# Edge-count scatters of a graph kernel: GpSimd's edge loop written out with constant columns, and a lag of scatters behind gathers that grows from six to twelve groups

## The edit

GpSimd's loop becomes a plain list of 98 groups with constant columns: gathers read `dst_i` and scatters read `cidx_all` and `cnt_all` directly, DVE's staging copies and the `settled` semaphore steps go, and waits are on constants. `scattered(g)` says how many groups of scatters are issued by the end of group g: none in groups 0 to 6, then 86 spread over groups 7 to 97, with five groups among these that have gathers only; the last twelve come after the last gather. The wait for the cleared matrix moves from group 4 to group 6. SyncE's `feed` follows the same count, starts without waiting for the cleared matrix, and issues the 16 loads of the attention layers' weights after `feed(8)` instead of ahead of `feed(4)`.

```diff
--- before.py
+++ after.py
@@ -62,7 +62,8 @@
 FILTERED_AT = 5
 FEATURES_AT = 3
 EDGES_AT = 1
-LOCKED = True
+LAST_BEHIND = 12
+WEIGHTS_BEHIND = 8
 NF = len(FETCHED)
 KB = 112
 HI = 5
@@ -72,8 +73,17 @@
 BY_VECTOR = ()
 BY_SCALAR = (0, 1, 2, 3, 4)
 EARLY_SLOTS = 11
-BEHIND = 4
+BEHIND = 6
+FED_EARLY = 4
 EARLIER = 2 * ROUND * EP
+
+
+def scattered(g):
+    return max(0, g + 1 - BEHIND) * (NG - LAST_BEHIND) // (NG - BEHIND)
+
+
+assert all(0 <= scattered(g) - scattered(g - 1) <= 1 for g in range(1, NG)) and scattered(NG - 1) == NG - LAST_BEHIND
+
 SPLIT = P // 16 * 16
 BIG = 1e30
 FLOOR = -1e20
@@ -228,9 +238,6 @@
         los = [staged[:, u * G:(u + 1) * G] for u in range(2)]
         hi_is = [staged[:, (2 + u * HI) * G:(2 + u * HI + HI) * G].rearrange("p (k s) -> p k s", k=HI) for u in range(2)]
         hi_k = col(HI * G).rearrange("p (k s) -> p k s", k=HI)
-        dcur = [col(G).bitcast(i32) for _ in range(2)]
-        cidx = [col(G).bitcast(i32) for _ in range(2)]
-        cnt = [col(G) for _ in range(2)]
         trash_i = col(ROUND).bitcast(i32)
         trash = col(ROUND)
         hi_now = col(HI * NF).rearrange("p (k f) -> p k f", k=HI)
@@ -431,31 +438,35 @@
                 load_targets(sp, u, u)
             for a in range(EARLY_FILLS, FILLS):
                 clear(a)
-            for l, (wq, bq, wk, bk, wv, bv, ws, bs) in enumerate(layers):
-                for w, dest in ((wq, wq_(l)), (wk, wk_(l)), (wv, wv_(l)), (ws, ws_(l))):
-                    sp.dma_start(dest, w).then_inc(sem("layer_weights"), 16)
-                for b, i in ((bq, 12 + l), (bk, 14 + l)):
-                    sp.dma_start(BC[:, i:i + 1], b.rearrange("(f o) -> f o", o=1)).then_inc(sem("layer_weights"), 16)
-                sp.dma_start(BR[:, 128 * l:128 * l + 128], bv.rearrange("(o f) -> o f", o=1).to_broadcast([128, 128])).then_inc(sem("layer_weights"), 16)
-            sp.dma_start(BC[F:128, 16:17], layers[0][7].rearrange("(f o) -> f o", o=1)).then_inc(sem("layer_weights"), 16)
-            sp.dma_start(BR[:, 256:320], layers[1][7].rearrange("(o f) -> o f", o=1).to_broadcast([128, F])).then_inc(sem("layer_weights"), 16)
+            def load_layers():
+
+                for l, (wq, bq, wk, bk, wv, bv, ws, bs) in enumerate(layers):
+                    for w, dest in ((wq, wq_(l)), (wk, wk_(l)), (wv, wv_(l)), (ws, ws_(l))):
+                        sp.dma_start(dest, w).then_inc(sem("layer_weights"), 16)
+                    for b, i in ((bq, 12 + l), (bk, 14 + l)):
+                        sp.dma_start(BC[:, i:i + 1], b.rearrange("(f o) -> f o", o=1)).then_inc(sem("layer_weights"), 16)
+                    sp.dma_start(BR[:, 128 * l:128 * l + 128], bv.rearrange("(o f) -> o f", o=1).to_broadcast([128, 128])).then_inc(sem("layer_weights"), 16)
+                sp.dma_start(BC[F:128, 16:17], layers[0][7].rearrange("(f o) -> f o", o=1)).then_inc(sem("layer_weights"), 16)
+                sp.dma_start(BR[:, 256:320], layers[1][7].rearrange("(o f) -> o f", o=1).to_broadcast([128, F])).then_inc(sem("layer_weights"), 16)
 
             def feed(q, u):
 
-                if LOCKED and q > BEHIND:
-                    sp.wait_ge(sem("count_added"), 16 * G * (q - BEHIND))
+                landed = 16 * G * scattered(q - 1)
+                if landed:
+                    sp.wait_ge(sem("count_added"), landed)
                 sp.wait_ge(sem("target_matched"), NF * q)
                 load_targets(sp, q + 1, 1 - u)
                 sp.wait_ge(sem("fT_copied"), q)
                 load_features(sp, q + 1, 1 - u)
-                if LOCKED:
-                    sp.wait_ge(sem("count_added"), 16 * G * (q - BEHIND) + 16 * ROUND)
+                if scattered(q) > scattered(q - 1):
+                    sp.wait_ge(sem("count_added"), landed + 16 * ROUND)
                 sp.wait_ge(sem("matched"), G * q)
                 load_keys(sp, q + 1, 1 - u)
 
-            sp.wait_ge(sem("counts_cleared"), 16 * FILLS)
-            for q in range(BEHIND, NG - 1):
+            for q in range(FED_EARLY, NG - 1):
                 feed(q, q % 2)
+                if q == WEIGHTS_BEHIND:
+                    load_layers()
             sp.wait_ge(sem("count_added"), 16 * EJ)
             def load(k):
 
@@ -513,49 +524,39 @@
             nc.gpsimd.iota(trash_i, pattern=[[EP, ROUND]], base=N * ND, channel_multiplier=1).then_inc(sem("trash_iota"), 1)
             nc.gpsimd.iota(lane_i, pattern=[[0, 1]], base=0, channel_multiplier=1).then_inc(sem("lanes_set"), 1)
 
-            def settled():
-
-
-                pool.sem_inc(sem("pool_waited"), 1)
-
-            def gather(g, u, s):
-                pool.indirect_dma_start(gx[u][:, s * F:(s + 1) * F], None, xj_dram,
-                                        bass.IndirectOffsetOnAxis(ap=dcur[u][:, s:s + 1], axis=0)
-                                        ).then_inc(sem(f"gathered{u}"), 16)
-
-            def scatter(h, s, index, value):
-
-                if s % ROUND == 0:
-                    pool.wait_ge(sem("count_added"), 16 * G * h + 16 * s)
-                    settled()
-                pool.indirect_dma_start(cnt_dram, bass.IndirectOffsetOnAxis(ap=index[:, s:s + 1], axis=0),
-                                        value[:, s:s + 1], None, compute_op=ALU.add
+            def gather(g, s):
+
+                pool.indirect_dma_start(gx[g % 2][:, s * F:(s + 1) * F], None, xj_dram,
+                                        bass.IndirectOffsetOnAxis(ap=dst_i[:, g * G + s:g * G + s + 1], axis=0)
+                                        ).then_inc(sem(f"gathered{g % 2}"), 16)
+
+            def scatter(h, s):
+
+                if s == 0:
+                    pool.wait_ge(sem("indexed"), 2 * (h + 1))
+                if s % ROUND == 0 and h + s:
+                    pool.wait_ge(sem("count_added"), 16 * (G * h + s))
+                t = h * G + s
+                pool.indirect_dma_start(cnt_dram, bass.IndirectOffsetOnAxis(ap=cidx_all[:, t:t + 1], axis=0),
+                                        cnt_all[:, t:t + 1], None, compute_op=ALU.add
                                         ).then_inc(sem("count_added"), 16)
 
-            def group(g, u, scatters):
-                pool.wait_ge(sem("targets_staged"), g + 1)
-                if scatters:
-                    pool.wait_ge(sem("counts_staged"), 2 * (g - BEHIND) + 2)
-                settled()
+            pool.wait_ge(sem("xj_stored"), 32)
+            for g in range(NG):
+                if g == BEHIND:
+                    pool.wait_ge(sem("counts_cleared"), 16 * FILLS)
+                if g > 1:
+                    pool.wait_ge(sem("messages"), g - 1)
                 for s in range(0, G, ROUND):
-                    if scatters:
+                    for h in range(scattered(g - 1), scattered(g)):
                         for e in range(ROUND):
-                            scatter(g - BEHIND, s + e, cidx[u], cnt[u])
+                            scatter(h, s + e)
                     for e in range(ROUND):
                         if s + e not in FETCHED:
-                            gather(g, u, s + e)
-
-            pool.wait_ge(sem("xj_stored"), 32)
-            for g in range(BEHIND):
-                group(g, g % 2, False)
-            pool.wait_ge(sem("counts_cleared"), 16 * FILLS)
-            with pool.Fori(BEHIND // 2, NG // 2) as k:
-                for u in range(2):
-                    group(2 * k + u, u, True)
-            pool.wait_ge(sem("indexed"), 2 * NG)
-            for h in range(NG - BEHIND, NG):
+                            gather(g, s + e)
+            for h in range(NG - LAST_BEHIND, NG):
                 for s in range(G):
-                    scatter(h, s, cidx_all[:, h * G:(h + 1) * G], cnt_all[:, h * G:(h + 1) * G])
+                    scatter(h, s)
 
             def normalize(g):
                 pool.wait_ge(sem("sums_out"), 2 * (g + 1))
@@ -684,9 +685,9 @@
                                              ).then_inc(sem("spread_by_scalar"), 1)
 
             load_features(act, 2, 0)
-            for g in range(BEHIND):
-                edge_group(g, g % 2, edges=g < BEHIND - 1, features=g < BEHIND - 2)
-            with act.Fori(BEHIND // 2, NG // 2 - 1) as k:
+            for g in range(FED_EARLY):
+                edge_group(g, g % 2, edges=g < FED_EARLY - 1, features=g < FED_EARLY - 2)
+            with act.Fori(FED_EARLY // 2, NG // 2 - 1) as k:
                 for u in range(2):
                     edge_group(2 * k + u, u)
             for u in range(2):
@@ -903,17 +904,6 @@
                     link(nc.vector.tensor_scalar(trash_all[:, e:EJ:ROUND], key_all[:, e:EJ:ROUND], -1.0, trash[:, e:e + 1], ALU.mult, ALU.add))
                 dve.wait_ge(sem("edges_ready"), 1)
 
-            def stage_targets(g, u):
-
-                nc.vector.tensor_copy(dcur[u], dst_i[:, bass.ds(g * G, G)]).then_inc(sem("targets_staged"), 1)
-
-            def stage_counts(h, u, first):
-
-                if not first:
```

(25 more changed lines are left out.)

## What the kernel has to compute

```python
def setup_inputs(seed=0):
    ...
    x = -0.0005121 + 1.001 * jax.random.normal(..., (3125, 64), jnp.float32)
    src = jax.random.randint(..., (100000,), 0, 3125, jnp.int32)
    dst = jax.random.randint(..., (100000,), 0, 3125, jnp.int32)
    _o = jnp.argsort(dst, stable=True)
    src = src[_o]
    dst = dst[_o]
    edge_attr_16 = jax.random.uniform(..., (100000, 16), jnp.float32, 0.0, 1)

def _L0_gnn_ref(atomic_embedding, f_ij, pair_indices, W_att, W_i, b_i, W_j, b_j, W_v, b_v, res_dense_W, res_dense_b, res_res_W, res_res_b, gate):
    ...
    idx_i = pair_indices[0]
    idx_j = pair_indices[1]
    xa = ssp(x)
    g = jnp.einsum('pr,fr->pf', f_ij, W_att)
    x_i = ssp(jnp.einsum('nf,gf->ng', xa, W_i) + b_i)
    x_j = ssp(jnp.einsum('nf,gf->ng', xa, W_j) + b_j)
    msg = x_j[idx_j] * g
    m = x_i + jax.ops.segment_sum(msg, idx_i, num_segments=n_atoms)
    for k in range(res_dense_W.shape[0]):
        h = ssp(jnp.einsum('nf,gf->ng', m, res_dense_W[k]) + res_dense_b[k])
        m = m + jnp.einsum('nf,gf->ng', h, res_res_W[k]) + res_res_b[k]
    m = ssp(m)
    return gate * x + jnp.einsum('nf,gf->ng', m, W_v) + b_v

def _transformer_conv(x, src, dst, wq, bq, wk, bk, wv, bv, ws, bs):
    q, k, v = ...            # projections, (n, 2 heads, 64)
    alpha = jnp.einsum('ehc,ehc->eh', q[dst], k[src]) / jnp.sqrt(C)
    amax = jax.ops.segment_max(alpha, dst, num_segments=n)
    ex = jnp.exp(alpha - amax[dst])
    denom = jax.ops.segment_sum(ex, dst, num_segments=n)
    a = ex / (denom[dst] + 1e-16)
    out = jax.ops.segment_sum(a[:, :, None] * v[src], dst, num_segments=n)
    return out.mean(axis=1) + x @ ws + bs

edge_index = jnp.stack([src, dst])
x = _layernorm(x + _L0_gnn_ref(x, edge_attr_16, edge_index, ...), axis=-1)
x = _layernorm(x + _L1_gnn_ref(x, edge_index, ...), axis=-1)   # two _transformer_conv
```

## Baseline

| what | us |
|---|---|
| median of 3 runs | 3351.1 |
| lowest and highest | 3349.13, 3362.03 |
| the profiled execution | 3350.33 |
| its span | 3348.5 |

### One profiled run, no edit

The page is one execution under the profiler, slowest core; times in us unless marked ns, Lnnn a source line. Parts: engine busy times, 40 slices in busy tenths (PEclk is TensorE's granted clock), DMA queues, the critical chain, the costliest instruction groups (busy, mean ns, idle before and its releaser), DMA issues.

```text
span 3348.5 us, 59501 instructions
## 1 busy us (share of the span) xinstructions
PE 2939.7 (88%) x17102; PEld 2137.7 (64%) x17102; DVE 2722.5 (81%) x6822; ACT 1803.6 (54%) x4722; POOL 2494.8 (75%) x1568
## 2 busy tenths in 40 slices
PE   3889999999999999999999999867888888999996
PEld 2788898888888988888988888632222222322222
DVE  4778888888888888888888888677777775778876
ACT  3556666666666666666666666634555543344343
POOL 1188888888888888888888888626888876678874
PEclk6899999999999999999999999978999999999998
DMA  8744434443444444434444444145445441333320
GB/s 287 313 67 67 66 67 66 66 65 65 65 65 66 68 67 67 66 65 65 65 65 65 65 65 65 3 108 161 134 143 153 143 140 41 81 81 82 92 56 10
DMA packets 272225, 296.58 MB, mean 89 GB/s; under 512 B 142606, under 2 KB 222071, under 8 KB 272141
## 3 DMA queue, kind: packets, MB, share of 16 engines
q1 hardware_dynamic: 143617, 278.36, 27.9%
q0 software_dynamic: 125440, 13.32, 12.8%
q10 hardware_dynamic: 3084, 3.84, 0.4%
HBM read 214.04 MB, written 81.32 MB: 88 GB/s over the span
## 4 chain that ended last, share of the span: by engine, by line
POOL 39%; PE 20%; DMA 14%; issue 13%; DVE 7%; SPq 3%; ACT 3%; POOLq 1%; DVEq 0%; ACTq 0%
POOL edge_counts L531 26%; DMA edge_counts<-small 13%; POOL nodes_and_gaps L522 7%; PE PS L1509 6%; PE PS L1532 6%; PE PS L1541 3%; SPq L394 3%; POOL scores L586 2%; POOL late_scores L586 2%; POOL counts_and_logs L569 2%; DVE PS L1258 1%; DVE counts_and_logs L1233 1%; PE PS L1521 1%; PE PS L1409 1%; DMA edge_counts<-counts_and_logs 1%
## 5 line engine op out<-in xcount | busy, mean ns | idle before, releaser
L531 POOL DMA_INDIRECT edge_counts<-small x752 | 1203.0, 1600 | 279.1 <-issue 279.1
L1409 PE MATMUL PS<-spread_pieces,source_onehots 128*128 128x320 f32 x7840 | 1265.0, 316 | 141.3 <-ACT spread_pieces L683 128.8
L1409 PEld LDWEIGHTS PS<-spread_pieces,source_onehots 128*128 128x128 f32 x7840 | 1193.7, 192 | 165.7 <-ACT spread_pieces L683 160.3
L683 ACT ACTIVATE spread_pieces<-scores,h_features 128x128 fp32r<-128x128 f32 x3920 | 1168.7, 390 | 98.2 <-DVE scores L1030 95.0
L1397 PE MATMUL PS<-row_table,target_onehots 125*128 125x320 f32 x3920 | 658.4, 315 | 38.5 <-DVE nodes_and_gaps L988 18.2
L1397 PEld LDWEIGHTS PS<-row_table,target_onehots 125*128 125x128 f32 x3920 | 594.6, 191 | 121.1 <-DVE nodes_and_gaps L988 84.7
L522 POOL DMA_INDIRECT nodes_and_gaps<-xj_rows,small x392 | 420.0, 1071 | 206.6 <-issue 69.8
L586 POOL TENSOR_TENSOR late_scores<-late_scores,max_of_targets 125x896 f32<-125x896 f32 x199 | 418.4, 2140 | 104.9 <-ACT max_of_targets L759 80.9
L994 DVE TENSOR_SCALAR source_onehots<-scores,h_features 128x632 fp32r<-128x632 f16 x784 | 465.4, 594 | 1.6
L668 ACT ACTIVATE scores<-nodes_and_gaps 128x512 fp32r<-128x512 f32 x98 | 62.0, 632 | 744.9 <-DVE nodes_and_gaps L1018 744.9
L988 DVE SCALAR_TENSOR_TENSOR nodes_and_gaps<-PS,small,nodes_and_gaps 128x64 f32<-128x64 f32 x1568 | 439.1, 280 | 21.3
(11 more groups left out here) (196 smaller groups left out, 2525.3 us busy)
## 6 DMA issues: line engine op xcount, KB each, us to landing
counts_and_logs<-edge_counts SPq DMA_DIRECT2D x70, 980.0 KB
edge_counts<-counts_and_logs SPq DMA_DIRECT2D x50, 766.0 KB, 14.4
edge_counts<-counts_and_logs SPq DMA_DIRECT2D x35, 980.0 KB
nodes_and_gaps<-tile_keys SPq DMA_DIRECT2D x48, 512.0 KB
counts_and_logs<-tile_keys SPq DMA_DIRECT2D x47, 512.0 KB
v_nodes<-fetch_targets SPq DMA_DIRECT2D x48, 312.5 KB
scores<-fetch_targets SPq DMA_DIRECT2D x48, 312.5 KB
running_max<-fetch_targets SPq DMA_DIRECT2D x47, 312.5 KB
```

The costliest lines, as they stand in the source:

```text
L531: pool.indirect_dma_start(cnt_dram, bass.IndirectOffsetOnAxis(ap=index[:, s:s + 1], axis=0), value[:, s:s + 1], None, compute_op=ALU.add). ...
L683: nc.scalar.activation(spread_pieces[:, s, :, h, :], pieces[:, :, s * F:(s + 1) * F], ACT.Copy, scale=hi_is[u][:, h, s:s + 1]).then_inc(se ...
L1409: ins = nc.tensor.matmul(PS[:, b, 0:HI * F], onehot[:, s, b * P:b * P + 128], spread_pieces[:, s, i].rearrange("p h f -> p (h f)"), start= ...
```

## Timing with the edit

Slower: a run takes 2.2% more time than it did.

The changed kernel takes 3427.6 us (median of 4 runs, 3420.0 to 3433.6) against 3356.6 us in runs beside it (4 runs, 3349.1 to 3371.8): a ratio of 1.0219, 95% interval 1.0197 to 1.0240. It is slower by 2.2%. The profiled execution took 3433.6 us, with a span of 3431.8.

A forecast was written before the change was run, and what follows sets the result against it. GpSimd was taken to pace the edge phase. Start 196, 86 groups 1763, gather-only groups 27, late rounds 226 and issue 5 put count loads at 2217, 15 us later; less 7 slack, 8 us more: 3359 us, within 3332 to 3384.

The forecast's parts named there:

- GpSimd bounds the edge phase, at 20.75 us a group: Edge phase: GpSimd sets the pace, 20.75 us for each group with scatters; DVE and TensorE alone would need about 19.2.
- The first scatter round starts near 196 us: Start of the edge loop: DVE's fifth message loses its 10.9 us wait, letting the first scatter round start near 196.
- 24 late rounds and the issue take 231 us: Behind the last gather: 24 late rounds at 9.4 us are 226, and 5 to the issue of the count loads.
- The counts have 7 us of slack: Between edges and scores: the counts have about 7 us of slack against the node work, given back in the sum.
- Constant columns save 0.25 us a group: GpSimd's edge loop: constant columns and waits save an estimated 0.25 us a group, so 86 groups at 20.5 are 1763.
- A gather-only group costs GpSimd 5.4 us and nothing else: GpSimd's edge loop: four gathers take about 5.4 us, so the five gather-only groups add 27 us.
- The strongest counter-case of the prediction: GpSimd's edge loop: waits and addresses in registers cost more than allowed, group falls to 20.1 us, time 3325; faster 0.23.
- the other side (3380 us): Edge loop: DVE and TensorE cannot keep 19.2 us a group, the loop shrinks less, time goes to 3380; slower 0.33.
- Their pace: Edge phase: DVE and TensorE alone would need about 19.2 us a group.

## Looking back

### Why the prediction was wrong

I expected 3359 us, with 3332 to 3384 as the range, and a difference within noise; the kernel took 3427.6 us. The place was right (GpSimd's scatters and their landings up to the loads of the counts), but one term of the sum was far too small: that of the gather-only groups.

**Main cause.** Count scatters were moved from the edge loop to behind the last gather. Between a lag of six throughout and the changed kernel, six more groups of them took 111.7 us there, and the loop, where they had cost some 92 us, became only 37.8 us shorter. With all other parts of the change kept and the lag held at six throughout, the kernel took 3353.1 us, the same as before (ratio 1.0009). Letting the lag grow from six to twelve took it to 3427.6 us, and letting it grow from four to twelve to 3417.6 us (ratio 1.0209). Growth alone is the loss.

Why it costs so much is a sum with two sides, taken between the steady lag of six and the changed kernel:

- Behind the last gather, six more groups are twelve more rounds. Late rounds go from 12 to 24, and the stretch from the first late scatter to the loads of the counts from 113.5 us (2097.8 to 2211.3) to 225.2 us (2060.0 to 2285.2): 111.7 us more, 18.6 a group. A round there is four scatters and then a wait until they have landed. Among the gathers the landing is hidden behind two gathers, and a group's scatters cost GpSimd 15.3 us, so 91.8 us for six groups. The landings that nothing hides any more are thus 19.9 us.
- In return the loop ends only 37.8 us sooner (2097.8 to 2060.0), 6.3 us a group instead of 15.3. The missing 54.0 us are the larger part of the loss. Some 42 of them are lost at the five gather-only groups. The other 12 are lost at group 6, ahead of the first scatters: leaving out its scatters gained only 4 us, since GpSimd then waited 13.8 us for DVE's message (first round at 199.8 against 182.7, where a group takes 20.8).
- The difference, 73.9 us, is how much later the loads of the counts go out. The medians are 74.5 us apart (of runs at two times; by the ratios to before it is 70), and the two profiled executions 86.7, of which 12.8 came behind the first use of the counts. The path had no room: with the steady lag ScalarE already waited 17.3 us for counts. After the change TensorE, DVE and GpSimd's other work had nothing to do, as this row of the changed kernel shows (busy us and instructions of each engine, granted clock of TensorE, DMA share, GB/s):

```profile
2180.00:2295.00 115.00, 0.00 (x0) 0.00 (x0) 0.00 (x0) 1.59 (x1) 68.40 (x44) 0.50 0.24 18
```

The Trainium skill, page "DMA: Bandwidth & Descriptors", section "Anatomy of one DMA — SWDGE (gpsimd) path", says that most of a small DMA's fixed time, about 2 us, is the wait until its write is confirmed in the target memory. The trace agrees in size: GpSimd idles 1.6 to 2.2 us between late rounds. It doesn't show what that time is made of. The section "Rules for kernel authors" of the same page says why a round must be waited for at all: an accumulating DMA reads its destination and writes it later, so a write of another DMA that lands in between is lost. No run here left that wait out.

**Step by step.**

- *GpSimd bounds the edge phase, at 20.75 us a group.* This held: the written-out kernel with a lag of four throughout ran 20.70 us a group (3354.8 us, ratio to before 1.0013).
- *The first scatter round starts near 196 us.* Held: 199.8.
- *24 late rounds and the issue take 231 us.* Held: 225.2.
- *The counts have 7 us of slack.* Nearly: in the profiled executions the loads went out 83.8 us later and DVE's first step on the counts started 70.5 us later (2295.5 against 2225.0), so 13.3 us.
- *Constant columns save 0.25 us a group.* Wrong: 0.05 us (20.75 to 20.70). A scatter took 1.60 us on average in the written-out program as in the loop with a register, so the register was not what it cost. Over 86 groups this term is some 17 us off.
- *A gather-only group costs GpSimd 5.4 us and nothing else.* This is the step that failed. The 86 groups and five gather-only ones took 1860 us (199.8 to 2060.0) where I had 1790. Of these 70 us, 40.4 were waits of over 1 us for a round to land and 13.3 waits for DVE's messages; the constant columns are nearly all the rest. Of the landing waits 6.3 us lie ahead of the first gather-only group, and the kernel with the steady lag of six has them too (6.4). The other 34.1 and the 13.3 make 9.5 us for each gather-only group, on top of the 5.4.

**Where the waits come from.** In the steady loop GpSimd is behind, DVE waits for gathered rows, and SyncE's loads fit themselves in. In the kernel before a key load went out during a gather pair, when the round had just landed. First GpSimd, then SyncE:

```profile
503.01 1.55 POOL L531 DMA_INDIRECT edge_counts<-small  x1 [0.30 <-issue]
504.87 1.08 POOL L522 DMA_INDIRECT nodes_and_gaps<-xj_rows,small  x1 [0.30 <-issue]
506.26 0.98 POOL L522 DMA_INDIRECT nodes_and_gaps<-xj_rows,small  x1 [0.30 <-DMA edge_counts<-small]
507.54 1.62 POOL L531 DMA_INDIRECT edge_counts<-small  x1 [0.30 <-issue]
```
```profile
505.95 0.34 SPq L362 DMA_DIRECT2D nodes_and_gaps<-tile_keys  x1
```

A gather-only group puts GpSimd about 12 us ahead (15.3 us of scatters left out, less a wait of 2.8). First it runs into the two buffers of gathered rows and waits 2.8 us for DVE. Then DVE comes last, and it decides when SyncE loads: the changed kernel issued targets, features and keys while a round was being written.

```profile
516.88 0.26 SPq L378 DMA_DIRECT2D v_nodes<-fetch_targets  x1
...
522.00 0.34 SPq L369 DMA_DIRECT2D nodes_and_gaps<-tile_keys  x1
```
```profile
520.00:522.00 2.00, 2.00 (x13) 1.82 (x13) 1.98 (x7) 0.00 (x0) 1.70 (x2) 1.00 0.59 86
522.00:524.00 2.00, 2.00 (x16) 2.00 (x15) 1.97 (x10) 0.00 (x0) 1.39 (x3) 1.00 0.93 206
524.00:526.00 2.00, 2.00 (x15) 2.00 (x14) 1.83 (x6) 0.73 (x2) 0.61 (x1) 1.00 0.86 209
```

The round's last scatter began at 520.4, and the next round could start only at 527.7, 7.3 us later, where a late round without such traffic needed 3.2 to 4.0. With every load of SyncE held back until a round had landed, at the same bytes, the landing waits of 400 to 1900 us fell from 35.5 to 12.6 us, the last gather came 21.9 us sooner and the time fell from 3427.6 to 3404.3 us. So some 20 us of the loss are these collisions (23.3 by the medians, 20 by the ratios 1.0219 and 1.0159). What is left, ratio 1.0159, is 51.2 us at the loads of the counts (2262.5 against 2211.3 with the steady lag of six). By the same working as above, 19.1 of these are landings that nothing hides. The other 32.1 are time that the loop still doesn't give back: GpSimd waits 13.8 us for DVE ahead of the first round, 12.3 us for DVE behind the gather-only groups and 12.6 us for landings (38.7 us in all, but the steady lag of six has 6.4 us of waits for landings near its start that this kernel lacks). No kernel had a steady lag of twelve, so what late rounds cost without gather-only groups is worked out here and not measured.

The Trainium skill says in "DMA: Bandwidth & Descriptors", section "Queues, rings and completion order", that each DMA engine takes turns between its queues packet by packet. The trace fits this (the round that landed beside the target, feature and 512 KB key loads took about twice as long), but shows no order of single packets.

The strongest counter-case of the prediction, a faster group of 20.1 us, didn't happen. A group dearer than its price was named as the other side (3380 us), but with too slow a DVE and TensorE as its reason. Their pace was as I had assumed: DVE's messages behind a gather-only group came 19.3 us apart (523.6 and 542.9 us). What DVE cost came through the two buffers, as waits of 2.5 to 2.9 us behind each gather-only group.

Open stays the end. In the profiled execution some 13 us more were lost behind the first use of the counts (1136.3 us from there to the end, against 1123.5 before and 1123.5 with the steady lag of six). In all five kernels whose lag grows this stretch was longer than before, by 3 to 13 us. TensorE's granted clock was at 0.50, its 1.2 GHz level, at the end of its idle stretch, and in the 40 us from the first use 0.73 against 0.74 before, so that start alone doesn't explain it.

DVE's additions of counts to scores, compared one by one, show two steps. About 6 us are lost in the first 175 us, at a granted clock of 0.85 against 0.88. Another 6.5 come between 505 and 585 us behind the first use, where TensorE makes the second attention layer's projections. Here are the 20 us from 550 us behind the first use on, before and after:

```profile
2775.00:2795.00 20.00, 18.55 (x77) 5.10 (x76) 2.83 (x5) 10.63 (x15) 20.00 (x11) 1.00 0.00 0
```
```profile
2845.50:2865.50 20.00, 20.00 (x49) 5.24 (x48) 2.73 (x4) 5.70 (x8) 20.00 (x11) 0.57 0.00 0
```

TensorE is busy throughout after, but at a granted clock of 0.57 instead of 1.00, and gets through fewer matmuls (49 against 77 in the rows). With growth from six to nine the clock was 0.73 there and 8 us were lost; with growth from four to twelve it was 0.92 and nothing was. So the second step goes with the clock. What lowered it, and where the first step comes from, no run isolated.

### What to carry to other kernels

Work that is taken out of a bound loop and put behind it is worth moving only if it costs less there than in the loop: a scatter round whose landing was hidden behind gathers cost 7.6 us of GpSimd in the loop and 9.1 to 9.5 behind it. And count what the loop gives back by its end and not by the instructions left out: here 6.3 us a group instead of 15.3. Before counting on a stage "with nothing to do" behind the loop, look how long the other path into the next stage has room; here it was 13 us, while eight more groups behind the loop made the loads of the counts 84 us later. And in a loop whose transfers have settled behind each other, an irregular step shifts the phases of engines and queues: read from the timeline what else runs when a transfer lands, and don't price the step by its own instructions alone.

### What the runs showed of the hardware

- A static program gave GpSimd's indirect DMAs no shorter times than a loop with registers: 1602 ns against 1600 a scatter, 0.30 us between two, 20.70 against 20.75 us a group.
- A round of four scatters of 128 addresses let the next round start 3.2 to 4.0 us after its last one had begun when no load ran beside it, and 7.3 us when target and feature loads had gone out up to 3.6 us before that scatter and a key load of 512 KB 1.6 us behind it.
- Late rounds alternate between a wait of about 1.7 and 2.2 us (1.81 and 2.23 before the last two of the changed kernel). In the kernel before, whose late rounds have one semaphore step more each, all but the first were 2.2 to 2.3. No run shows the cause.
